# Attention scores in seven PSUM banks: exponentials of 512 and 1536 columns instead of two of 1024

### What is the reference?

```python
def _L0_attn_ref(hidden_states, Wqkv_w, Wqkv_b, out_w, out_b):
    qkv = hidden_states @ Wqkv_w.T + Wqkv_b
    qkv = qkv.reshape(b, s, 3, H, HD)
    q, k, v = (qkv[:, :, 0], qkv[:, :, 1], qkv[:, :, 2])
    softmax_scale = 1.0 / np.float32(np.sqrt(HD))
    scores = jnp.einsum('bthd,bshd->bhts', q, k) * softmax_scale
    attn = jax.nn.softmax(scores, axis=-1)
    ctx = jnp.einsum('bhts,bshd->bthd', attn, v).reshape(b, s, d)
    return ctx @ out_w.T + out_b
...
x = x + _layernorm(_L0_attn_ref(_layernorm(x), Wqkv_w, Wqkv_b, out_w, out_b))
x = x + _layernorm(_L0_ffn_ref(_layernorm(x), kernel, bias))
# _L0_ffn_ref: fake-quantised x @ kernel + bias, relu, fake-quantised again
```

### What does the change do?

Scores now have seven banks: one bank (psA) for the first chunk of each pair and two slots of three banks for the other three chunks, used in turn. ScalarE takes 512 columns and then 1536. The four shifts of a pair are issued together behind one wait, for the first exponential of the pair before. The context has one bank, so the first value product of a tile waits for VectorE's copy of the context before (raw_ok). The products for the sums go to the free slot of three, behind the scores of pair 4; the shifts of pair 5 wait for VectorE's inverse of them (rd_ok), and VectorE makes the inverse ahead of the sum of pair 3 rather than behind that of pair 4. At the start of a tile the value product of the first chunk moves from pair 1 to pair 2.

```diff
--- before.py
+++ after.py
@@ -179,9 +179,9 @@
     st1.close()
 
     ps3 = ExitStack()
-    psS = [ps3.enter_context(nc.psum_tensor("psS%d" % i, [128, 1024], F32)) for i in range(3)]
-    psO = [ps3.enter_context(nc.psum_tensor("psO0", [128, 512], F32)),
-           ps3.enter_context(nc.psum_tensor("psO1", [128, 512], F32))]
+    psS = [ps3.enter_context(nc.psum_tensor("psS%d" % i, [128, 1536], F32)) for i in range(2)]
+    psA = ps3.enter_context(nc.psum_tensor("psA", [128, 512], F32))
+    psO = ps3.enter_context(nc.psum_tensor("psO", [128, 512], F32))
     ps3.close()
     ps1 = ExitStack()
     psT = ps1.enter_context(nc.psum_tensor("psT", [128, 2048], BF16))
@@ -563,66 +563,62 @@
             if n == 0:
                 e.wait_ge(proj_ev, 320)
             if g == 0:
-                if t >= 2:
-                    e.wait_ge(rd_ok, t - 1)
+                if t >= 1:
+                    e.wait_ge(raw_ok, t)
                 if t % 4 == 0:
                     e.wait_ge(v_ld[h % 2], 32 * (h // 2 + 1))
-            for j in range(2):
-                kc = 2 * g + j
-                mm = e.matmul(psO[t % 2][:], Vh[h % 2][:, kc * 128:(kc + 1) * 128],
-                              P[g // 2][:, g % 2 * 1024 + j * 512:g % 2 * 1024 + (j + 1) * 512],
+            for j in ((1, 2, 3) if g % 2 else (0,)):
+                kc = g // 2 * 4 + j
+                mm = e.matmul(psO[:], Vh[h % 2][:, kc * 128:(kc + 1) * 128], P[g // 2][:, j * 512:(j + 1) * 512],
                               start=(kc == 0), stop=(kc == 31), skip_group_check=True)
             mm.then_inc(pv_mm, 1)
 
-        def scores(n):
-            t, g = n // NG, n % NG
-            p, qt = t // 4 % 2, t % 4
-            for j in range(2):
-                kc = 2 * g + j
-                mm = e.matmul(psS[n % 3][:, j * 512:(j + 1) * 512], Kh[p][:, kc * 128:(kc + 1) * 128],
-                              Qh[p][:, qt * 512:(qt + 1) * 512], start=False, stop=True)
-            mm.then_inc(s_mm, 1)
-
-        def shifts(n, half):
-
-            t = n // NG
-            p, qt = t // 4 % 2, t % 4
-            for j in range(2):
-                r = 64 * half + 32 * j
-                e.matmul(psS[n % 3][:, j * 512:(j + 1) * 512], onesm[r:r + 1, :],
-                         negc[p][r:r + 1, qt * 512:(qt + 1) * 512], start=True, stop=False,
-                         tile_position=(r, 0))
-
+        def bank(M, j):
+
+            return psS[M % 2][:, (j - 1) * 512:j * 512] if j else psA[:]
+
+        M = 0
         for t in range(NT):
             h, qt = t // 4, t % 4
             p = h % 2
+            q = slice(qt * 512, (qt + 1) * 512)
             if qt == 0:
                 e.wait_ge(k_ld[p], 16 * (h // 2 + 1))
                 e.wait_ge(q_ld[p], 32 * (h // 2 + 1))
             for m in range(NP):
-                n = t * NG + 2 * m
+                if M == 0:
+                    e.wait_ge(proj_ev, 319)
+                else:
+                    e.wait_ge(p_exp, 2 * M - 1)
+                if t >= 1 and m == DEN_P + 1:
+                    e.wait_ge(rd_ok, t)
+
+                for j in range(4):
+                    r = 32 * j
+                    e.matmul(bank(M, j), onesm[r:r + 1, :], negc[p][r:r + 1, q], start=True, stop=False,
+                             tile_position=(r, 0))
+                for j in range(4):
+                    kc = 4 * m + j
+                    mm = e.matmul(bank(M, j), Kh[p][:, kc * 128:(kc + 1) * 128], Qh[p][:, q],
+                                  start=False, stop=True)
+                    if j in (0, 3):
+                        mm.then_inc(s_mm, 1)
                 if t >= 1 and m == DEN_P:
 
-                    e.wait_ge(raw_ok, t)
                     e.wait_ge(den_ok, t)
+                    e.wait_ge(p_exp, 2 * M)
                     for c in range(4):
-                        mm = e.matmul(psO[(t - 1) % 2][:, c:c + 1], accb[:, c:512:4],
-                                      onesm[:, 0:1], start=True, stop=True, skip_group_check=True)
+                        mm = e.matmul(psS[(M + 1) % 2][:, c:c + 1], accb[:, c:512:4], onesm[:, 0:1],
+                                      start=True, stop=True, skip_group_check=True)
                     mm.then_inc(den_mm, 1)
-                if n >= 4:
-                    e.wait_ge(p_exp, n - 2)
-                if n == 2:
-                    e.wait_ge(proj_ev, 318)
-                shifts(n, 0)
-                if n >= 2:
-                    e.wait_ge(p_exp, n - 1)
-                shifts(n + 1, 1)
-                scores(n)
-                scores(n + 1)
-                if n >= 4:
-                    values(n - 3)
-                if n >= 2:
-                    values(n - 2)
+
+                if m == 2:
+                    values(2 * M - 4)
+                if M >= 2:
+                    values(2 * M - 3)
+                if m != 1 and M >= 1:
+                    values(2 * M - 2)
+                M += 1
         n = NT * NG
         e.wait_ge(p_exp, n)
         for k in (3, 2, 1):
@@ -812,11 +808,12 @@
         def keep_context(t):
 
             v.wait_ge(pv_mm, NG * (t + 1))
-            v.tensor_copy(raw[t % 2][:], psO[t % 2][:]).then_inc(raw_ok, 1)
+            v.tensor_copy(raw[t % 2][:], psO[:]).then_inc(raw_ok, 1)
 
         def invert_sums(t):
             v.wait_ge(den_mm, t + 1)
-            v.reciprocal(rdT[t % 2][:], psO[t % 2][:, 0:4]).then_inc(rd_ok, 1)
+
+            v.reciprocal(rdT[t % 2][:], psS[(NP * (t + 1) + DEN_P + 1) % 2][:, 0:4]).then_inc(rd_ok, 1)
 
         def normalise_context(t):
             v.wait_ge(rd_ld, 16 * (t + 1))
@@ -835,13 +832,13 @@
             if t >= 2:
                 normalise_context(t - 2)
             for m in range(2, NP):
+                if m == DEN_P - 1 and t >= 1:
+                    invert_sums(t - 1)
                 v.wait_ge(p_exp, n + 2 * m + 2)
                 v.drain()
                 v.tensor_add(acc[:], acc[:], P[m][:]).then_inc(acc_ok, 1)
                 if m == 2 and 2 <= t < 50:
                     quant_kernel((t - 2) // 3, (t - 2) % 3)
-                if m == DEN_P and t >= 1:
-                    invert_sums(t - 1)
             v.drain()
             v.tensor_add(acc2[:], acc[:, 0:1024], acc[:, 1024:2048])
             v.drain()
@@ -854,7 +851,7 @@
         v.wait_ge(pv_mm, NG * NT)
         v.wait_ge(ctx_st[1], 256)
         v.drain()
-        v.tensor_mul(ctxst[(NT - 1) % 2][:], psO[(NT - 1) % 2][:], rdB[(NT - 1) % 2][:]).then_inc(ctx_ev, 1)
+        v.tensor_mul(ctxst[(NT - 1) % 2][:], psO[:], rdB[(NT - 1) % 2][:]).then_inc(ctx_ev, 1)
         v.drain().then_inc(stage_end, 1)
         v.wait_ge(stage_end, 3)
 
@@ -1032,8 +1029,10 @@
                 if t >= 1 and g % 2 == 0 and g != 2:
 
                     s.wait_ge(acc_ok, 7 * (t - 1) + max(1, g // 2))
-                s.activation(P[g // 2][:, g % 2 * 1024:(g % 2 + 1) * 1024], psS[n % 3][:], AF.Exp,
-                             scale=SMS).then_inc(p_exp, 1)
+                if g % 2 == 0:
+                    s.activation(P[g // 2][:, 0:512], psA[:], AF.Exp, scale=SMS).then_inc(p_exp, 1)
+                else:
+                    s.activation(P[g // 2][:, 512:2048], psS[n // 2 % 2][:], AF.Exp, scale=SMS).then_inc(p_exp, 1)
                 n += 1
         s.drain().then_inc(stage_end, 1)
         s.wait_ge(stage_end, 3)
```

### What does the profiler show before the change?

How to read it: one execution, slowest core, us unless ns; L and a number is a source line. 1 busy time by engine, 2 the same in 40 slices (tenths; PEclk the granted TensorE clock), 3 DMA queues, 4 the chain that set the end, 5 groups by cost and what they waited for, 6 DMA issues and landing times.

```text
span 2899.1 us, 41331 instructions; the slowest of 8 cores (2882.0 to 2899.1 us)
## 1 busy us (share of the span) xinstructions
PE 2794.2 (96%) x14589; PEld 1218.5 (42%) x14589; DVE 1658.5 (57%) x2243; ACT 1350.7 (47%) x1369; POOL 57.0 (2%) x106
## 2 busy tenths in 40 slices
PE   4999999999999999999999999999999968999996
PEld 2444444444444444444444444444444423444442
DVE  4545534444432122267777777777766544888887
ACT  4623300000000000288888888888888852444443
POOL 0100000000010000000000000000000000000000
PEclk9999999999999999999999999999999988999998
DMA  7564432323212212333433333433333452223231
GB/s 205 165 154 144 130 100 82 102 82 102 81 54 69 68 39 75 81 75 86 77 80 84 78 81 84 80 72 86 82 62 59 70 90 58 57 61 86 60 80 58
DMA packets 205223, 249.48 MB, mean 86 GB/s; under 512 B 119052, under 2 KB 174464, under 8 KB 192096
## 3 DMA queue, kind: packets, MB, share of 16 engines
q1 hardware_dynamic: 182744, 199.47, 25.7%
q0 software_dynamic: 17856, 44.74, 9.6%
q10 hardware_dynamic: 4424, 2.64, 0.3%
HBM read 221.88 MB, written 67.39 MB: 100 GB/s over the span
## 4 chain that ended last, share of the span: by engine, by line
PE 92%; DMA 3%; ACT 1%; DVE 1%; DVEq 1%; issue 1%; SPq 0%; ACTq 0%; POOLq 0%
PE psF L497 22%; PE psS L582 17%; PE psO L572 15%; PE psF L490 14%; PE psY L650 8%; PE psF L660 7%; PE psS L592 7%; DMA xst<-x 1%; DMA rdB<-rdh 1%; PE psT L481 1%; DMA rdh<-rdT 1%; ACT h1fm L980 1%; PE psN L508 1%; DMA wvb<-x 0%; DVE bn L687 0%
## 5 line engine op out<-in xcount | busy, mean ns | idle before, releaser
L1035 ACT ACTIVATE P<-psS 128x1024 bf16<-128x1024 f32 x1024 | 992.8, 1022 | 467.3 <-PE psS L582 458.8
L497 PE MATMUL psF<-h1fm,wfc 128*128 128x512 bf16 x3072 | 671.3, 379 | 1.9 <-ACT h1fm L980 1.9
L840 DVE TENSOR_TENSOR acc<-acc,P 128x2048 bf16<-128x2048 bf16 x384 | 470.5, 1225 | 189.3 <-ACT P L1035 171.1
L572 PE MATMUL psO<-P,Vh 128*128 128x512 bf16 x2048 | 527.0, 380 | 8.0 <-DVE rdT L819 7.1
L582 PE MATMUL psS<-Qh,Kh 128*128 128x512 bf16 x2048 | 532.7, 383 | 0.0
L497 PEld LDWEIGHTS psF<-h1fm,wfc 128*128 128x128 bf16 x3072 | 296.8, 98 | 363.8 <-issue 12.4
L490 PE MATMUL psF<-wvb,h1fm 128*128 128x512 bf16 x1984 | 431.5, 380 | 0.0
L710 DVE TENSOR_SCALAR qk<-psF,bqkv_sb 128x512 bf16<-128x512 f32 x192 | 143.8, 750 | 363.5 <-PE psF L497 356.9
L572 PEld LDWEIGHTS psO<-P,Vh 128*128 128x128 bf16 x2048 | 200.5, 98 | 251.5 <-issue 11.4
L490 PEld LDWEIGHTS psF<-wvb,h1fm 128*128 128x128 bf16 x1984 | 193.9, 98 | 232.3 <-issue 2.0
L702 DVE TENSOR_TENSOR vst<-psF,bvB 128x512 bf16<-128x512 f32 x128 | 88.1, 691 | 335.0 <-PE psF L490 303.1
(11 more groups left out here) (117 smaller groups left out, 1410.7 us busy)
## 6 DMA issues: line engine op xcount, KB each, us to landing
xst<-x SPq DMA_DIRECT2D x24, 1024.0 KB, 8.8
wfc<-wqk POOLq DMA_DIRECT2D x32, 512.0 KB, 6.8
ktst<-kernT SPq DMA_DIRECT2D x16, 1024.0 KB, 8.8
khh<-qk SPq DMA_DIRECT2D x128, 128.0 KB, 1.8
kst<-kern SPq DMA_DIRECT2D x16, 1024.0 KB, 10.5
out<-zt SPq DMA_DIRECT2D x16, 1024.0 KB, 5.4
rdB<-rdh SPq DMA_DIRECT2D x63, 256.0 KB, 5.9
Kh<-khh SPq DMA_DIRECT2D x15, 1024.0 KB, 9.5
```

The costliest lines, as they stand in the source:

```text
L497: mm = e.matmul(psB[n % 4], wfc[fc % 2][:, dc * 128:(dc + 1) * 128], h1fm[:, dc * 4096 + tt * 512:dc * 4096 + (tt + 1) * 512], start=(dc = ...
L572: mm = e.matmul(psO[t % 2][:], Vh[h % 2][:, kc * 128:(kc + 1) * 128], P[g // 2][:, g % 2 * 1024 + j * 512:g % 2 * 1024 + (j + 1) * 512], s ...
L840: v.tensor_add(acc[:], acc[:], P[m][:]).then_inc(acc_ok, 1)
L1035: s.activation(P[g // 2][:, g % 2 * 1024:(g % 2 + 1) * 1024], psS[n % 3][:], AF.Exp, scale=SMS).then_inc(p_exp, 1)
```

### What were the times without the change?

| | |
|---|---|
| median of 3 runs | 2900.01 us (2899.95 to 2902.55) |
| the profiled execution's own time | 2901.07 us |
| its span | 2899.1 us (cores: 2882.0 to 2899.1) |
| TensorE busy (PE) | 2794.2 us, 96% |
| VectorE busy (DVE) | 1658.5 us, 57% |
| ScalarE busy (ACT) | 1350.7 us, 47% |
| share of the chain that ended last: PE, DMA, ACT, DVE | 92%, 3%, 1%, 1% |
| of it scores (L582), values (L572), shifts (L592) | 17%, 15%, 7% |
| exponentials (L1035) | 1024 of 1022 ns |
| granted TensorE clock | 0.987 to 0.99 |

### Did it help?

The kernel now needs 0.56% less time.

The changed kernel takes 0.9944 of the time of the kernel before, with a 95% interval from 0.9920 to 0.9968. That is about 16 us less, between 9 and 23 us. Some executions were disturbed by a lower clock on one die; without them the medians are 2881.5 us (14 runs) and 2901.8 us (11 runs), 20 us apart and within that interval. The profiled execution took 2883.72 us.

A forecast was written before the change was run, and what follows sets the result against it. TensorE was taken to bound the attention stage, with no ScalarE in the chain. Sum: 2900 - 35 (shifts) + 9 (sum products) + 13 (step 0 stops) + 2 (steps 1 and 2) = 2889 us, range 2866 to 2910.

The forecast's parts named there:

- the price of the products for the sums: Attention stage, sum products now between scores and values: an estimated 0.15 us a tile more, 9 us back.
- A gain of 0.09 us in six or seven pairs of a tile: Attention stage: shifts take 0.33 us instead of 0.42, a pair 2.16 instead of 2.25; 35 us less in 64 tiles.
- A stop of 0.8 us in each of 16 tiles with step 0: TensorE before the shifts of pair 5, waiting for VectorE's inverse behind the quantising step: 13 us; steps 1 and 2, 2 us.
- the slower case that was named: Slice's load not moving forward: VectorE's wait of about 3 us and part of step 2 stop TensorE; about 2920 us.
- The shared context bank at no cost: Start of a tile's value products: no cost, since the context copy ends shortly before values of pair 2 begin.
- 512 plus 1536 columns of ScalarE at the same cost as before: ScalarE's exponentials in a pair: same cost expected, with 1.94 us of work and 0.31 us idle.

### Why was the prediction right in direction and mechanism, and which terms of its sum failed?

The forecast was 2889 us after 2900, 11 us faster. Measured was a ratio of 0.9944, about 16 us faster (9 to 23), and the attention stage became 21.5 us shorter. The direction, the range of 2866 to 2910 us and the mechanism held; the size did not. The step that failed is the price of the products for the sums: 9 us in the forecast, about 2 us as measured. Stops of TensorE near the end of the stage, 3.5 us more than before, were left out altogether, which hid a part of that error.

**The main cause.** The first exponential of a pair now has 512 columns instead of 1024, ends sooner, and no longer holds up the four shifts of the next pair. A pair of TensorE's work takes 2.16 us instead of 2.25. From the sum products of one tile to those of the next it takes 17.41 us instead of 17.99 where nothing else stops it (the changed kernel with the quantising moved behind the inverse: 45 tiles from 1309.8 to 2093.4 us; the kernel before: 43 tiles from 1308.8 to 2082.2). That is 0.57 us in each of 64 tiles, 37 us. With exponentials of 1024 columns and all else as changed, the shifts started 0.15 us after the first exponential of the pair before had ended, a pair took 2.26 us again and the kernel 1.0138 of before (it has a wait of 29.4 us of its own, behind a pair with fewer value products); in the changed kernel that exponential ends 0.70 us ahead of the shifts. With the four shifts issued together in the kernel before, a pair also took 2.26 us and the kernel 1.0020 of before. So it is the size of the exponential and neither the order nor the banks.

**What was given back.** Before, TensorE needed VectorE's inverse of the sums only some five pairs after it had made them, for the first value products of the next tile; now it needs it one pair later, and stands for it: 18.1 us of idle time in the mean of the cores, in two kinds. In the tiles that quantise the kernel it was 8.8 us of idle time. These stops cost more than that, some 12.4 us: with the quantising step moved behind the inverse they were gone, the stage was 11.7 us shorter although the stops of the other kind grew by 0.7 us, and the kernel took 0.9895 of before. The other 9.3 us are one or two stops near the end of the stage, when three loads of output weights fill the DMA engines; with those loads cut into twelve parts over three tiles (and the quantising moved) the stops fell from 10.0 to 3.9 us.

**The sum, in the stage.** 37 us less, 12.4 us more for the quantising tiles, and 3.5 us more for the late stops, which the kernel before had too, with 5.8 us: 21 us less, against 21.5 measured from the first to the last shift.

Point by point:

- *A gain of 0.09 us in six or seven pairs of a tile, 35 us in 64 tiles.* Right. The 37 us above have the sum products in them, so without those some 39 us were gained. The 0.09 us was read from the one place in the kernel before where TensorE came late for another reason, behind the sum products: there the shifts took 0.33 us, not 0.42. Such a place shows what a wait costs without an experiment.
- *The sum products between scores and values at 0.15 us a tile more, 9 us back.* Wrong, and the step that failed is the comparison. The new pair with them takes 2.28 us, 0.12 more than a plain one, about as estimated; but before, the sum products with the pair behind them took 2.26 us, and since this pair was not among the six or seven that gain, the sum has to go from there. The difference is 0.02 to 0.03 us a tile, about 2 us.
- *A stop of 0.8 us in each of 16 tiles with step 0, 13 us, and 2 us for steps 1 and 2.* About right. A tile that quantises has one of three steps. By the starts of the shifts, step 0 (the multiplication of a new slice) lengthened the pair by 0.60 us in the mean of the cores, 9.6 us in 16 tiles, step 2 by 0.15 us, 2.5 us in all, and step 1 not at all. On single cores step 0 cost 6.5 to 13.1 us. VectorE's wait for the slice, 18.8 us in the mean of the eight cores before, is 3.0 us after, because the slice's load, which follows the inverse in the queue, is issued 11.3 us ahead of VectorE's need instead of 9.1, as foreseen. So the slower case that was named, a load that does not move forward, did not come.
- *The late stop* was not in the prediction. The page before had it: the value products waited 7.1 us for the inverse, in a row that I passed over, while the prediction says that the inverse was not needed until a tile later. It was needed after about five pairs, so a long transfer already stopped TensorE there; with one pair of slack the same transfers cost 9.3 us instead of 5.8.
- *The shared context bank at no cost.* Right: the value products wait 0.9 us in all, and none of it for the copy.
- *512 plus 1536 columns of ScalarE at the same cost as before.* Right: 597 plus 1451 ns in place of two of 1022.

The Trainium skill, page "ScalarE: Activation LUTs", section "What ACT_TABLE_LOAD costs", gives an instruction with immediate scale and bias a fixed part of 186 ns and 0.833 ns a column; by it 512, 1024 and 1536 columns would take 613, 1039 and 1466 ns (estimates). This case's trace agrees within 17 ns: 597, 1022 and 1451.

On the late stop, the Trainium skill says on the page "DMA: Bandwidth & Descriptors", section "Issuing engines are not separate DMA queues", that transfers started by different engines run on the same 16 DMA engines and interleave. The trace agrees: beside the three loads started by GpSimd the 2 KB store of the inverse, which the sync engine sends, took 10.7 us from issue to landing, and 1.4 us in the tile before (the changed kernel with the quantising moved, core 1).

### What carries over to other kernels?

When a producer frees a buffer for the engine that bounds the kernel, look at how long the piece is that must end first, and not only at whether the producer has idle time: ScalarE idled 0.31 us in each pair, and TensorE still waited for it. Where a change makes the bounding engine need a result sooner, list everything that stands ahead of that result in its engine's order, transfers and rare steps included, and read their waits on all cores. Take the price of a stop from the starts of the work behind it and not from idle time alone, which said 8.8 us here where the stage lost 12. A pair or tile that is special already (here the one with the sum products) is compared with itself.

### What did the runs show of the hardware?

- Four one-row products on four row groups start within 0.01 us of each other and hold TensorE 0.33 us until the first full product, against 0.22 us from one full product to the next (0.86 for four). How much of that is the change to row groups and back was not measured alone.
- During a stop of TensorE of 13.58 us its granted clock fell to the lower of its two levels, 1.2 GHz: the first shift after it took 0.58 us instead of 0.38, and the stretch from 2290 to 2310 us, in which the stop ended, had 0.62 of the full clock in the mean.
- With the DMA engines full (a share of 1.09), the two transfers that spread 512 reciprocals took 10.7 us (a store of 2 KB) and 18.2 us (a load of 256 KB) from issue to landing, and VectorE waited 15.81 us for them; in the tile before, ahead of the loads of weights, they took 1.4 and 3.4 us.
- With exponentials of 1024 columns the shifts that wait for one start 0.15 us after it has ended.
